# A recommendation tower on one core: the last 64 samples in one block, planned pauses of TensorE left empty, interactions and layers in a new order

## The chip, the core and the metric

The kernel runs on one core of a Trainium2 chip. The metric is device time of one launch in microseconds (us), the median of several runs. Below, TensorE is PE, VectorE DVE, ScalarE ACT, GpSimd POOL and SyncE SP, as in the profile.

## What is computed

512 samples, each with 26 table lookups (128 numbers each) and one dense row. All pairs of the 27 vectors of a sample are multiplied (351 dot products), and a small network follows.

```python
e = stack([tbl_f[ids[:, f]] for f in range(26)], axis=1)      # 512 x 26 x 128
combined = concatenate([e, r_dense_x[:, None, :]], axis=1)     # 512 x 27 x 128
z = einsum('bfd,bgd->bfg', combined, combined)[:, triu_i, triu_j]   # 512 x 351
h = concatenate([z, r_dense_x], axis=1)                        # 512 x 479
h = maximum(h @ W_top1 + b_top1, 0)                            # 479 x 512
h = maximum(h @ W_top2 + b_top2, 0)                            # 512 x 256
y = h @ W_top3                                                 # 256 x 1
```

## The kernel before

The samples' vectors are brought into `emb` (128 numbers on the partitions, 512 samples, 32 slots per sample) in two ways.

Ten features (`ONEHOT`) are read by matmul. Their tables are cut into 86 chunks of 128 rows. For each chunk VectorE makes a mask of 128 x 512 (which sample wants which row), ScalarE and VectorE split the table into a high and a low part, and TensorE multiplies both by the mask and adds into PSUM (`one_hot`). A piece, called "hot" in the plan, is two chunks, four matmuls; there are 43. When a feature is complete, ScalarE copies its sum to `emb` (`copy_hot`). Masks stand in a ring of 14 (`MASK_RING`), which VectorE refills as chunks get done.

The other 16 features are gathered. GpSimd issues 64 indirect DMAs of 128 rows each, 8 samples per DMA, into the ring `gathered` of 24. They are grouped in 18 steps (`STEP_AT`): steps 0 to 14 have four gathers each (32 samples), step 15 two, steps 16 and 17 one each. `transpose(k)` turns the rows of step k on TensorE into PSUM (`p_t`), and it first waits until all gathers of the step have landed (`gather_in[k]`). ScalarE copies them to `emb` (`copy_t`). `interact(k)` multiplies each sample's vectors by themselves into `p_z`, VectorE packs the product into `merged` (`merge(k)`).

For the network the samples are cut into blocks (`BLOCK_AT`): three of 128, one of 64, two of 32. The merged products of a block are spread to `z` by VectorE (`spread`, quadrants 0 and 1) and ScalarE (`spread_act`, quadrants 2 and 3), four copies per quadrant (`copy_to_z`). Then TensorE runs layer 1, VectorE and ScalarE take its output to `h1`, TensorE runs layer 2, ScalarE its output to `h2`, TensorE layer 3, ScalarE the result to `y`, and SyncE writes `y` out at the end. `TILES1` and `TILES2` say in how many column tiles a layer's output is cut.

SyncE loads ids and tables while the one-hot stage runs, then, after the last table, x, `second`, the dense rows, w1 (1 MB), w2 (0.5 MB), w3 and b2.

Each engine works off its own list in a fixed order. The lists come from a planner in the same file: `jobs()` gives each piece of work an engine, an estimated time, what it needs and, for some, a time before which it can't begin (`at`; for transposes that is `landing()`, when its gathers should have landed). `plan()` takes at each step the piece that can start first, and of equals the one with the longest work behind it. Where it sees a gap on TensorE it can put in `fill`, matmuls of zeros that nobody reads. The planner's times set the order only; at run time every step waits on its semaphores.

Of the kernel before, what the change touches and what calls it, by code (L numbers as in the profile page):

```python
# [5 lines left out]
F32 = mybir.dt.float32  # L6
# [6 lines left out]
P = 128  # L13
B = 512
# [22 lines left out]
STEPS = len(STEP_AT) - 1  # L37
GROUP = 4
PAIR = 2
PAIRED_STEPS = 8  # L40
# [34 lines left out]
def step_groups(k):  # L75
    return range(STEP_AT[k] * SAMPLES // GROUP, STEP_AT[k + 1] * SAMPLES // GROUP)
# [2 lines left out]
GROUPS_MAX = max(len(step_groups(k)) for k in range(STEPS))  # L79


PAIRED_GROUPS = step_groups(PAIRED_STEPS).start


def steps_for(samples):
# [20 lines left out]
def tower(nc, table, gather_ids, hot_tables, hot_ids, x_t, x_rows, second, w1, w2, b2, w3, out):  # L106
    with ExitStack() as ctx:
        def sb(name, shape, dt):
            return ctx.enter_context(nc.sbuf_tensor(name, shape, dt))
# [23 lines left out]

        x_sb = sb("x_sb", [D, B], F32)
        emb = sb("emb", [D, B, PAD], F32)
        merged_pairs = sb("merged_pairs", [P, PAIRED_GROUPS, PAIR, MERGED], F32)
        merged = sb("merged", [P, B // GROUP - PAIRED_GROUPS, MERGED], F32)
# [300 lines left out]
        def _(pe):  # L438
# [28 lines left out]
            def interact(k):  # L467
                if k == 0:
                    pe.wait_ge(hot_copied, NH)
                    pe.wait_ge(pad_ready, 1)  # L470
                    pe.wait_ge(x_copied, 1)
                if k >= Z_RING:
                    pe.wait_ge(second_merged, k - Z_RING + 1)
                pe.wait_ge(t_copied, k + 1)
                if k < PAIRED_STEPS:
# [13 lines left out]
                last.then_inc(inter_done, 1)  # L489
# [87 lines left out]
def jobs():  # L577


    pe, dve, act = "PE", "DVE", "ACT"  # L580
    out = {}

    def job(engine, time, needs, *key, at=0.0, count=0):
        out[key] = (engine, time, needs, at, count)

    for e in range(NH):
        job(act, 0.72, [("residue", e - TABLE_RING, 1)], "shift", e, at=IDS_AT + IDS_STEP * e)
        for h in range(2):
            n = HC[e] // 2
            job(act, 0.1 + 0.128 * n, [("residue", e - TABLE_RING, 1), ("hot", FIRST_CHUNK[max(e - TABLE_RING + 1, 0)] // HOT_PIECE - 1)],  # L590
                "high", e, h, at=TABLE_AT + TABLE_STEP * e)
            job(dve, 0.52 * n, [("shift", e), ("high", e, h), ("hot", (FIRST_CHUNK[e] + (h + 1) * n - MASK_RING - 1) // HOT_PIECE)], "residue", e, h, at=IDS_AT)
        job(act, 1.11, [("hot", FIRST_CHUNK[e + 1] // HOT_PIECE - 1)], "hot_copy", e)
    for i in range(PIECES_HOT):
        e, c = CHUNKS[(i + 1) * HOT_PIECE - 1]
        job(pe, 0.93, [("residue", e, int(c >= HC[e] // 2)), ("hot_copy", e - 2)], "hot", i, count=8)
    job(act, 1.2, [("high", NH - 1, 1)], "x_copy", at=48.0)
    for k in range(STEPS):
        n = len(step_gathers(k))
        job(pe, 0.125 * n, [("t_copy", k - T_RING)], "transpose", k, at=landing(STEP_AT[k + 1]), count=2 * n)  # L600
        job(act, 0.17 + 0.11 * n, [("transpose", k)], "t_copy", k)
        paired = k < PAIRED_STEPS
        job(pe, (0.24 if paired else 0.14) * n, [("t_copy", k), ("hot_copy", NH - 1), ("x_copy",), ("merge", k - Z_RING)], "interact", k, count=(16 if paired else 32) * n)
        job(dve, 0.22 + (0.145 if paired else 0.1) * n, [("interact", k)], "merge", k)
    for n in range(BLOCKS):
        size = block_samples(n)
        merges = [("merge", steps_for(BLOCK_AT[n + 1]) - 1)]
        for s in LOW_QUADRANTS:
            job(dve, 0.69 + 0.0045 * size, merges, "spread", n, s)
        for s in HIGH_QUADRANTS:  # L610
            job(act, 0.76 + 0.007 * size, merges, "spread_act", n, s)
        job(pe, LAYER_TIME[size, TILES1[n]], [("spread", n, LOW_QUADRANTS[-1]), ("spread_act", n, HIGH_QUADRANTS[-1]),
            ("layer1_low", n - L_RING), ("layer1_high", n - L_RING), ("interact", STEPS - 1) if n == BLOCKS - 2 else ("hot_copy", NH - 1)], "layer1", n, count=64 * TILES1[n])
        job(dve, 0.15 + 0.0042 * size, [("layer1", n), ("layer2", n - L_RING)], "layer1_low", n)
        job(act, 0.18 + 0.0034 * size, [("layer1", n), ("layer2", n - L_RING)], "layer1_high", n)
        job(pe, LAYER_TIME[size, TILES2[n]] / 2, [("layer1_low", n), ("layer1_high", n), ("layer3", n - 1) if n < BLOCKS - 1 else ("t_copy", STEPS - T_RING), ("y_out", y_of(n) - 1) if n < BLOCKS - 1 else None], "layer2", n, count=32 * TILES2[n])
        job(act, 0.36 + 0.0018 * size, [("layer2", n), ("layer3", n - L_RING)], "layer2_out", n)
        job(pe, 0.2, [("layer2_out", n)], "layer3", n, count=8)
    for i in range(len(Y_AT) - 1):
        job(act, 0.38, [("layer3", last_block_of_y(i))], "y_out", i)  # L620
    return out


def plan(fill_least=4, fill_time=0.225):


    todo = jobs()
# [108 lines left out]
```

## Time and profile before

| | us |
|---|---|
| median of 3 runs | 108.7 (108.56 to 109.25) |
| profiled execution, its own time | 108.99 |
| its span in the profile | 107.1 |
| TensorE busy | 99.9 |
| VectorE busy | 72.3 |
| ScalarE busy | 62.7 |
| GpSimd busy | 66.0 |

The span is the stretch from the first to the last record of the profile; the device time holds about 1.9 us more around it. "Idle before" in a row is the time in which the engine did nothing ahead of that row, and the name behind the arrow is what released it.

### The profile page before, as it was taken

How to read it: one execution, taken by the hardware profiler on the slowest of the kernel's cores; microseconds unless marked ns; L12 is line 12 of the kernel's file. 1: busy time of each engine (PE TensorE's matmuls, PEld its weight loads, DVE VectorE, ACT ScalarE, POOL GpSimd, SP SyncE). 2: the span in 40 equal slices, each digit the busy share in tenths (PEclk: the TensorE clock that was granted, in tenths of full speed). 3: DMA queues.
4: the chain of work that ended last, by engine and by line, in shares of the span. 5: the costliest groups of instructions: out<-in, count | busy, mean ns of one | idle time of the engine just before them, and what ended most of it. 6: DMA issues, size and time to landing. Idle time of an engine off the chain costs nothing.

```text
span 107.1 us, 3912 instructions
## 1 busy us (share of the span) xinstructions
PE 99.9 (93%) x1665; PEld 80.4 (75%) x1665; DVE 72.3 (68%) x201; ACT 62.7 (59%) x130; POOL 66.0 (62%) x72
## 2 busy tenths in 40 slices
PE   5999999999999999997979999999999998958991
PEld 2346688888788768875869988998887987937890
DVE  4659999999999999997008999712291057185410
ACT  5067796887969784812250686634278059629623
POOL 3277777777777788777777777777777772000000
PEclk9999999999999999999999999999999999999999
DMA  2799788578789767999322122122212121000000
GB/s 51 224 329 403 210 259 304 141 286 293 171 321 291 188 254 214 151 254 345 100 63 55 51 55 54 51 63 66 55 49 55 49 58 49 6 0 6 6 6 1
DMA packets 6187, 14.96 MB, mean 140 GB/s; under 512 B 1893, under 2 KB 2021, under 8 KB 6027
## 3 DMA queue, kind: packets, MB, share of 16 engines
q1 hardware_dynamic: 3978, 10.25, 29.4%
q0 software_dynamic: 2048, 4.20, 15.9%
q8 instruction: 13, 0.21, 0.8%
q10 hardware_dynamic: 144, 0.26, 0.7%
q14 instruction: 4, 0.03, 0.1%
HBM read 14.70 MB, written 0.00 MB: 137 GB/s over the span
## 4 chain that ended last, share of the span: by engine, by line
PE 46%; POOL 27%; issue 11%; DMA 8%; ACT 4%; DVE 3%; ACTq 0%
POOL gathered L288 27%; PE p L505 16%; DMA gathered<-in_table,row_ids 8%; PE p_z L480 7%; PE p L523 6%; PE p_z L486 6%; PE p_t L464 5%; DVE emb L295 2%; ACT z L223 2%; PE p L453 1%; PE p L449 1%; PE p L531 1%; PE p_z L540 1%; ACT emb L381 1%; PE p_t L523 1%
## 5 line engine op out<-in xcount | busy, mean ns | idle before, releaser
L288 POOL DMA_INDIRECT gathered<-in_table,row_ids x64 | 65.1, 1018 | 22.2 <-issue 18.6
L449 PE MATMUL p<-mask,high 128*128 128x512 f32 x86 | 34.5, 401 | 0.0
L453 PE MATMUL p<-mask,low 128*128 128x512 f32 x86 | 34.2, 397 | 0.1
L312 DVE TENSOR_SCALAR mask<-hot_shifted 128x512 fp32r<-128x512 f32 x86 | 32.2, 435 | 2.2 <-ACT hot_shifted L366 2.2
L453 PEld LDWEIGHTS p<-mask,low 128*128 128x128 f32 x86 | 16.2, 188 | 4.9 <-DVE low L321 1.6
L449 PEld LDWEIGHTS p<-mask,high 128*128 128x128 f32 x86 | 16.2, 188 | 3.0
L505 PE MATMUL p<-z,w_sb 128*64 128x128 f32 (+2 forms) x384 | 17.4, 248 | 1.1 <-issue 0.6
L505 PEld LDWEIGHTS p<-z,w_sb 128*64 128x64 f32 x384 | 16.4, 137 | 2.1 <-issue 1.5
L381 ACT COPY emb<-p 128x512 f32<-128x512 f32 x10 | 11.3, 1126 | 7.6 <-PE p L453 7.6
L377 ACT CAST high<-tab 128x512 fp32r<-128x512 f32 (+1 forms) x20 | 12.1, 651 | 5.1 <-DMA tab<-in_hot_table 5.1
L321 DVE TENSOR_TENSOR low<-tab,high 128x512 fp32r<-128x512 f32 (+1 forms) x20 | 14.4, 718 | 0.0
L337 DVE TENSOR_SCALAR h<-p 64x512 f32<-64x512 f32 (+2 forms) x6 | 3.0, 505 | 14.3 <-PE p L505 14.3
L386 ACT COPY emb<-p_t 128x512 f32<-128x512 f32 (+2 forms) x18 | 9.4, 535 | 4.7 <-PE p_t L464 4.5
L464 PE MATMUL p_t<-identity,gathered 128*128 128x128 f32 x64 | 10.2, 281 | 0.9 <-DMA gathered<-in_table,row_ids 0.9
L223 ACT COPY z<-merged 27x32 f32<-27x32 f32 (+3 forms) x32 | 9.2, 288 | 2.3 <-DVE merged L329 1.9
L464 PEld LDWEIGHTS p_t<-identity,gathered 128*128 128x128 f32 x64 | 7.1, 140 | 3.7 <-DMA gathered<-in_table,row_ids 1.5
L223 ACT COPY z<-merged_pairs 27x128 f32<-27x128 f32 (+1 forms) x16 | 6.3, 394 | 5.5 <-DVE merged_pairs L329 5.3
L366 ACT ACTIVATE hot_shifted<-hot_raw,chunk_row 128x512 f32<-128x512 int32 x10 | 7.2, 721 | 3.6 <-DMA hot_raw<-in_hot_ids 3.6
L480 PE MATMUL p_z<-emb 128*64 128x54 f32 x256 | 7.9, 223 | 0.7 <-ACT emb L381 0.7
L480 PEld LDWEIGHTS p_z<-emb 128*64 128x64 f32 x256 | 7.6, 138 | 1.1 <-ACT emb L381 0.9
L523 PE MATMUL p<-h,w_sb 128*64 128x128 f32 (+2 forms) x160 | 8.2, 255 | 0.0
L394 ACT ACTIVATE h<-p 64x512 f32<-64x512 f32 (+2 forms) x6 | 2.7, 450 | 9.3 <-PE p L505 9.3
(38 smaller groups left out, 72.4 us busy)
## 6 DMA issues: line engine op xcount, KB each, us to landing
tab<-in_hot_table SPq DMA_DIRECT2D x6, 512.0 KB, 4.0
hot_raw<-in_hot_ids SPq DMA_DIRECT2D x10, 256.0 KB, 5.2
tab<-in_hot_table SPq DMA_DIRECT2D x3, 640.0 KB, 4.2
gathered<-in_table,row_ids POOLq DMA_INDIRECT x64, 3.3
w_sb<-in_w SPq DMA_DIRECT2D x1, 1024.0 KB
w_sb<-in_w SPq DMA_DIRECT2D x1, 512.0 KB
tab<-in_hot_table ACTq DMA_DIRECT2D x1, 256.0 KB, 3.0
tab<-in_hot_table SPq DMA_DIRECT2D x1, 256.0 KB, 4.9
```

Source lines behind the costliest of these rows:

```text
L223: last = copy(dst[:, :, :, s], source[:, :, j * CQ:j * CQ + columns(j)])
L288: nc.gpsimd.indirect_dma_start(gathered[:, g % G_RING, :], None, table, bass.IndirectOffsetOnAxis(row_ids[:, g:g + 1], 0)).then_inc(gather ...
L312: nc.vector.tensor_scalar(mask[:, m % MASK_RING, :], hot_shifted[:, e % TABLE_RING, :], float(-c), None, ALU.is_equal).then_inc(mask_ready, 1)
L321: nc.vector.tensor_tensor(low[:, slot, half(e, h)], tab[:, slot, half(e, h)], high[:, slot, half(e, h)], ALU.subtract).then_inc(low_ready, 1)
L377: nc.scalar.copy(high[:, e % TABLE_RING, half(e, h)], tab[:, e % TABLE_RING, half(e, h)]).then_inc(high_ready, 1)
L381: nc.scalar.copy(emb[:, :, NG + e], p_1[:, e % 2, :]).then_inc(hot_copied, 1)
L449: nc.tensor.matmul(p_1[:, e % 2, :], high[:, slot, c * D:(c + 1) * D], mask[:, m % MASK_RING, :], start=(c == 0), stop=False)
L453: last = nc.tensor.matmul(p_1[:, e % 2, :], low[:, slot, c * D:(c + 1) * D], mask[:, m % MASK_RING, :], start=False, stop=(c == HC[e] - 1))
L464: last = nc.tensor.transpose(p_t[:, k % T_RING, i * P:(i + 1) * P], gathered[:, g % G_RING, :], identity[:])
L480: last = nc.tensor.matmul(p_z[64 * half:64 * half + 64, k % Z_RING, i * w:(i + 1) * w], emb[:, first:first + PAIR, :], emb[:, first:first ...
L505: last = nc.tensor.matmul(l1_columns(n, c, c + 1)[i:i + rows, 0], w1_sb[:, t, c * P + i:c * P + i + rows], z[:, t, BLOCK_AT[n]:BLOCK_AT[n ...
L523: last = nc.tensor.matmul(l2_columns(n, m)[i:i + rows], w2_sb[:, c, m * P + i:m * P + i + rows], h1[:, n % L_RING, c, 0:block_samples(n)], ...
```

## The change

The last two blocks of 32 samples become one of 64, in layers 1 to 3 and in the copies of y (`BLOCK_AT`, `Y_AT`), and the four column tiles of the last layer 2 become two. `fill` matmuls are planned only where the gap is at least nine of them long plus 0.3 us (before: four). The condition that layer 1 of the block before the last follows the last interaction goes. The planner's times are other ones, for gathers, transposes, interactions, merges and layers, and the order of the three lists changes with them. Which steps keep two interactions side by side is written as a range; the steps are the same, 0 to 7.

```diff
-BLOCK_AT = [0, 128, 256, 384, B - 2 * PAD, B - PAD, B]
+BLOCK_AT = [0, 128, 256, 384, B - 2 * PAD, B]
...
-Y_AT = [0, 256, B - PAD, B]
+Y_AT = [0, 256, B - 2 * PAD, B]
 TILES1 = [2] * BLOCKS
-TILES2 = [2] * (BLOCKS - 1) + [4]
+TILES2 = [2] * BLOCKS
...
-GATHER_AT, GATHER_STEP, GATHER_STEP_HOT, GATHER_LANDS = 4.4, 1.26, 1.42, 3.0
+GATHER_AT, GATHER_STEP, GATHER_STEP_HOT, GATHER_LANDS = 4.8, 1.245, 1.385, 2.7
-HANDOVER = 0.15
+HANDOVER = 0.13
-LAYER_TIME = {(128, 2): 3.5, (64, 2): 2.3, (32, 2): 2.3, (32, 4): 1.1}
+LAYER1_TIME = {(128, 2): 3.68, (96, 2): 2.9, (64, 2): 2.1, (32, 2): 2.07, (32, 4): 1.1, (64, 4): 2.1}
...
-        job(pe, 0.125 * n, [("t_copy", k - T_RING)], "transpose", k, at=landing(STEP_AT[k + 1]), count=2 * n)
+        job(pe, 0.15 * n, [("t_copy", k - T_RING)], "transpose", k, at=landing(STEP_AT[k + 1]), count=2 * n)
...
-            ("layer1_low", n - L_RING), ("layer1_high", n - L_RING), ("interact", STEPS - 1) if n == BLOCKS - 2 else ("hot_copy", NH - 1)], "layer1", n, count=64 * TILES1[n])
+            ("layer1_low", n - L_RING), ("layer1_high", n - L_RING), ("hot_copy", NH - 1)], "layer1", n, count=64 * TILES1[n])
...
-def plan(fill_least=4, fill_time=0.225):
+def plan(fill_least=9, fill_time=0.225):
```

The order that comes of it is shown at two places. Lines of the kernel after are numbered nine higher there. A row with `gather_in6` begins the transposes of step 6; the row with `hot_copied` among the mask matmuls is the first chunk of the tenth feature, chunk 76, which opens piece 38.

TensorE, end of the one-hot stage, kernel before: transposes 6 stand behind piece 39.

```order
L449 MATMUL p_1<-mask,high 128x512 [waits mask_ready,high_ready,hot_copied]
L453 MATMUL p_1<-mask,low 128x512 [waits low_ready]
...
L449 MATMUL p_1<-mask,high 128x512 [waits mask_ready]
L453 MATMUL p_1<-mask,low 128x512
L464 MATMUL p_t<-identity,gathered 128x128 [waits t_copied,gather_in6]
L464 MATMUL p_t<-identity,gathered 128x128 x3
```

The same stretch of TensorE's list in the kernel after, from the transposes to piece 38 (six mask matmuls of pieces 36 and 37 in the middle left out):

```order
L473 MATMUL p_t<-identity,gathered 128x128 [waits t_copied,gather_in6]
L473 MATMUL p_t<-identity,gathered 128x128 x3
L458 MATMUL p_1<-mask,high 128x512 [waits mask_ready]
L462 MATMUL p_1<-mask,low 128x512
L458 MATMUL p_1<-mask,high 128x512 [waits mask_ready,high_ready]
L462 MATMUL p_1<-mask,low 128x512 [waits low_ready]
...
L458 MATMUL p_1<-mask,high 128x512 [waits mask_ready,high_ready,hot_copied]
L462 MATMUL p_1<-mask,low 128x512 [waits low_ready]
```

Transposes 6 moved ahead of pieces 35 to 39. Transposes 7, which stood behind the last piece, now stand ahead of piece 40, and transposes 3 moved ahead by two pieces.

TensorE, end of the program, kernel before: `p_t` and `p_z` rows are transposes and interactions, `z,w1_sb` is layer 1, `h1,w2_sb` layer 2, `h2,w3_sb` layer 3.

```order
L505 MATMUL p_1<-z,w1_sb 64x64 x32
L486 MATMUL p_z<-emb 32x27 x48
L464 MATMUL p_t<-identity,gathered 128x128 x2
L531 MATMUL p_2<-h2,w3_sb 1x128 x2
L523 MATMUL p_2<-h1,w2_sb 64x64 x16
L486 MATMUL p_z<-emb 32x27 x16
L505 MATMUL p_1<-z,w1_sb 64x32 x32
L531 MATMUL p_2<-h2,w3_sb 1x64 x2
L505 MATMUL p_1<-z,w1_sb 64x32 x32
L523 MATMUL p_2<-h1,w2_sb 64x32 x16
L523 MATMUL p_t<-h1,w2_sb 32x32 x32
```

The same in the kernel after:

```order
L532 MATMUL p_2<-h1,w2_sb 64x128 x16
L495 MATMUL p_z<-emb 32x27 x16
L473 MATMUL p_t<-identity,gathered 128x128 x2
L514 MATMUL p_1<-z,w1_sb 64x64 x32
L495 MATMUL p_z<-emb 32x27 x16
L540 MATMUL p_2<-h2,w3_sb 1x128 x2
L532 MATMUL p_2<-h1,w2_sb 64x64 x16
L514 MATMUL p_1<-z,w1_sb 64x64 x32
L540 MATMUL p_2<-h2,w3_sb 1x64 x2
L532 MATMUL p_t<-h1,w2_sb 64x64 x16
```

Interactions 14 and 15 and the transposes moved ahead of layer 1 of block 3, the last interactions ahead of layers 3 and 2 of the blocks before, and one layer 1 of 64 samples stands where two of 32 stood. On ScalarE the transposed copy of step 12 (`copy_t`) moved ahead of the spreads of block 2, and the transposed copy of step 6 ahead of x's copy.

## Rows read from the trace of the kernel before

**Rows 1.** Page: busy time of TensorE, and its granted clock in 40 slices

```profile
PE 99.9 (93%) x1665; PEld 80.4 (75%) x1665; DVE 72.3 (68%) x201; ACT 62.7 (59%) x130; POOL 66.0 (62%) x72
...
PEclk9999999999999999999999999999999999999999
```

**Rows 2.** Timeline, TensorE: start us, us, engine, line, operation, [idle before]

```profile
44.80 0.39 PE L449 MATMUL p<-mask,high 128*128 128x512 f32 x1
...
49.24 0.39 PE L453 MATMUL p<-mask,low 128*128 128x512 f32 x1
50.31 0.66 PE L464 MATMUL p_t<-identity,gathered 128*128 128x128 f32 x4 [0.68 <-DMA gathered<-in_table,row_ids]
50.73 0.48 PE L449 MATMUL p<-mask,high 128*128 128x512 f32 x1
...
54.82 6.74 PE L480 MATMUL p_z<-emb 128*64 128x54 f32 x224 [0.67 <-ACT emb L381]
```

**Rows 3.** Gather 27 and w1, issue and us to landing; all gathers, median

```profile
41.76 1.09 POOL L288 DMA_INDIRECT gathered<-in_table,row_ids  x1 [0.30 <-issue]
...
42.13 0.42 SPq L266 DMA_DIRECT2D w_sb<-in_w  x1
...
gathered<-in_table,row_ids POOLq DMA_INDIRECT x1, 8.5
...
gathered<-in_table,row_ids POOLq DMA_INDIRECT x64, 3.3
```

**Rows 4.** DMA queues, 44 to 46 us, then 46 to 48 us: packets, MB, share

```profile
q0 software_dynamic: 6, 0.01, 3.5%
...
q1 hardware_dynamic: 70, 0.53, 88.5%
```

**Rows 5.** Timeline, ScalarE: the copy of the last one-hot sum

```profile
53.75 1.02 ACT L381 COPY emb<-p 128x512 f32<-128x512 f32 x1 [2.15 <-PE p L453]
```

**Rows 6.** Timeline, TensorE, from interaction 11 to the last interaction

```profile
76.68 0.98 PE L486 MATMUL p_z<-emb 128*32 128x27 f32 x64
...
80.45 1.24 PE L540 MATMUL p_z<-blank 128*128 128x512 bf16 x5
81.64 3.75 PE L505 MATMUL p<-z,w_sb 128*64 128x128 f32 x64
...
90.97 2.09 PE L505 MATMUL p<-z,w_sb 128*64 128x64 f32 x64 [0.38 <-issue]
...
95.01 0.32 PE L486 MATMUL p_z<-emb 128*32 128x27 f32 x14 [1.07 <-issue]
...
95.62 0.60 PE L531 MATMUL p<-h,w_sb 128*1 128x128 f32 x4
96.15 1.15 PE L523 MATMUL p<-h,w_sb 128*64 128x64 f32 x32
97.23 0.46 PE L486 MATMUL p_z<-emb 128*32 128x27 f32 x32
```

**Rows 7.** Timeline, ScalarE, then VectorE: spreads, outputs, last copy, last merge

```profile
78.33 3.21 ACT L223 COPY z<-merged 27x128 f32<-27x128 f32 x8 [0.85 <-DVE merged L329]
...
88.47 2.40 ACT L223 COPY z<-merged 27x64 f32<-27x64 f32 x8 [1.02 <-DVE merged L329]
...
98.11 0.52 ACT L405 ACTIVATE h<-p,b_sb 128x64 f32<-128x64 f32 x2
...
105.35 0.17 ACT L413 COPY y<-p_t 1x32 f32<-1x32 f32 x1 [0.16 <-PE p_t L531]
...
93.16 0.42 DVE L337 TENSOR_SCALAR h<-p 64x256 f32<-64x256 f32 x1 [2.79 <-PE p L505]
...
98.17 0.19 DVE L329 COPY_PREDICATED merged<-second_sb,p_z 128x26 f32<-128x26 int32 x1
```

**Rows 8.** Timeline, TensorE, the start of the program

```profile
1.19 5.10 PE L544 MATMUL p<-blank 128*128 128x512 bf16 x12 [1.19 <-DVE blank L294]
6.12 2.75 PE L540 MATMUL p_z<-blank 128*128 128x512 bf16 x12
```

More of the change, by code:

```diff
@@ L39 @@
 PAIR = 2
-PAIRED_STEPS = 8
+PAIRED = range(0, 8)
 HALF = SLOTS // 2
@@ L79, with single_group @@
 GROUPS_MAX = max(len(step_groups(k)) for k in range(STEPS))
-PAIRED_GROUPS = step_groups(PAIRED_STEPS).start
+PAIRED_GROUPS = range(step_groups(PAIRED.start).start, step_groups(PAIRED.stop).start)
+def single_group(g):
+    return g if g < PAIRED_GROUPS.start else g - len(PAIRED_GROUPS)
 def steps_for(samples):
@@ L135, in tower @@
         emb = sb("emb", [D, B, PAD], F32)
-        merged_pairs = sb("merged_pairs", [P, PAIRED_GROUPS, PAIR, MERGED], F32)
-        merged = sb("merged", [P, B // GROUP - PAIRED_GROUPS, MERGED], F32)
+        merged_pairs = sb("merged_pairs", [P, len(PAIRED_GROUPS), PAIR, MERGED], F32)
+        merged = sb("merged", [P, B // GROUP - len(PAIRED_GROUPS), MERGED], F32)
         second_sb = sb("second_sb", [P, GROUPS_MAX, PAIR, HALF], I32)
@@ L195, in step_columns @@
             count = len(step_groups(k))
-            if k < PAIRED_STEPS:
+            if k in PAIRED:
                 both = p_z[:, k % Z_RING, 0:count * PAIR * SLOTS].rearrange("p (g s c) -> p g s c", g=count, s=PAIR)
@@ L201, in step_merged @@
         def step_merged(k, end):
-            if k < PAIRED_STEPS:
-                return merged_pairs[:, step_groups(k).start:step_groups(k).stop, :, 0:end]
-            return merged[:, step_groups(k).start - PAIRED_GROUPS:step_groups(k).stop - PAIRED_GROUPS, 0:end]
+            if k in PAIRED:
+                first = step_groups(k).start - PAIRED_GROUPS.start
+                return merged_pairs[:, first:first + len(step_groups(k)), :, 0:end]
+            first = single_group(step_groups(k).start)
+            return merged[:, first:first + len(step_groups(k)), 0:end]
         def step_second(k):
-            if k < PAIRED_STEPS:
+            if k in PAIRED:
                 return second_sb[:, 0:len(step_groups(k))]
@@ L215, in copy_to_z @@
             first, end = BLOCK_AT[n] // GROUP, BLOCK_AT[n + 1] // GROUP
-            if end <= PAIRED_GROUPS:
-                source = merged_pairs[32 * s:32 * s + SLOTS, first:end, s % PAIR]
+            if first in PAIRED_GROUPS:
+                source = merged_pairs[32 * s:32 * s + SLOTS, first - PAIRED_GROUPS.start:end - PAIRED_GROUPS.start, s % PAIR]
             else:
-                source = merged[32 * s:32 * s + SLOTS, first - PAIRED_GROUPS:end - PAIRED_GROUPS]
+                source = merged[32 * s:32 * s + SLOTS, single_group(first):single_group(first) + end - first]
             for j in range(4):
@@ L474, in interact @@
                 pe.wait_ge(t_copied, k + 1)
-                if k < PAIRED_STEPS:
+                if k in PAIRED:
                     w = PAIR * SLOTS
@@ L563 @@
 TABLE_AT, TABLE_STEP, IDS_AT, IDS_STEP = 6.0, 3.2, 5.6, 2.5
-GATHER_AT, GATHER_STEP, GATHER_STEP_HOT, GATHER_LANDS = 4.4, 1.26, 1.42, 3.0
+GATHER_AT, GATHER_STEP, GATHER_STEP_HOT, GATHER_LANDS = 4.8, 1.245, 1.385, 2.7
 HOT_UNTIL = 50.0
-HANDOVER = 0.15
+HANDOVER = 0.13
 FETCH_RATE, FETCH_AHEAD = 72.0, 350
-LAYER_TIME = {(128, 2): 3.5, (64, 2): 2.3, (32, 2): 2.3, (32, 4): 1.1}
+LAYER1_TIME = {(128, 2): 3.68, (96, 2): 2.9, (64, 2): 2.1, (32, 2): 2.07, (32, 4): 1.1, (64, 4): 2.1}
+LAYER2_TIME = {(128, 2): 1.95, (96, 2): 1.5, (64, 2): 1.15, (32, 2): 1.13, (32, 4): 0.76}
 def landing(gathers):
@@ L599, in jobs @@
         n = len(step_gathers(k))
-        job(pe, 0.125 * n, [("t_copy", k - T_RING)], "transpose", k, at=landing(STEP_AT[k + 1]), count=2 * n)
+        job(pe, 0.15 * n, [("t_copy", k - T_RING)], "transpose", k, at=landing(STEP_AT[k + 1]), count=2 * n)
         job(act, 0.17 + 0.11 * n, [("transpose", k)], "t_copy", k)
-        paired = k < PAIRED_STEPS
-        job(pe, (0.24 if paired else 0.14) * n, [("t_copy", k), ("hot_copy", NH - 1), ("x_copy",), ("merge", k - Z_RING)], "interact", k, count=(16 if paired else 32) * n)
-        job(dve, 0.22 + (0.145 if paired else 0.1) * n, [("interact", k)], "merge", k)
+        paired = k in PAIRED
+        job(pe, (0.24 if paired else 0.16) * n, [("t_copy", k), ("hot_copy", NH - 1), ("x_copy",), ("merge", k - Z_RING)], "interact", k, count=(16 if paired else 32) * n)
+        job(dve, 0.22 + (0.16 if paired else 0.105) * n, [("interact", k)], "merge", k)
     for n in range(BLOCKS):
@@ L611, in jobs @@
             job(act, 0.76 + 0.007 * size, merges, "spread_act", n, s)
-        job(pe, LAYER_TIME[size, TILES1[n]], [("spread", n, LOW_QUADRANTS[-1]), ("spread_act", n, HIGH_QUADRANTS[-1]),
-            ("layer1_low", n - L_RING), ("layer1_high", n - L_RING), ("interact", STEPS - 1) if n == BLOCKS - 2 else ("hot_copy", NH - 1)], "layer1", n, count=64 * TILES1[n])
+        job(pe, LAYER1_TIME[size, TILES1[n]], [("spread", n, LOW_QUADRANTS[-1]), ("spread_act", n, HIGH_QUADRANTS[-1]),
+            ("layer1_low", n - L_RING), ("layer1_high", n - L_RING), ("hot_copy", NH - 1)], "layer1", n, count=64 * TILES1[n])
         job(dve, 0.15 + 0.0042 * size, [("layer1", n), ("layer2", n - L_RING)], "layer1_low", n)
         job(act, 0.18 + 0.0034 * size, [("layer1", n), ("layer2", n - L_RING)], "layer1_high", n)
-        job(pe, LAYER_TIME[size, TILES2[n]] / 2, [("layer1_low", n), ("layer1_high", n), ("layer3", n - 1) if n < BLOCKS - 1 else ("t_copy", STEPS - T_RING), ("y_out", y_of(n) - 1) if n < BLOCKS - 1 else None], "layer2", n, count=32 * TILES2[n])
-        job(act, 0.36 + 0.0018 * size, [("layer2", n), ("layer3", n - L_RING)], "layer2_out", n)
-        job(pe, 0.2, [("layer2_out", n)], "layer3", n, count=8)
+        job(pe, LAYER2_TIME[size, TILES2[n]], [("layer1_low", n), ("layer1_high", n), ("layer3", n - 1) if n < BLOCKS - 1 else ("t_copy", STEPS - T_RING), ("y_out", y_of(n) - 1) if n < BLOCKS - 1 else None], "layer2", n, count=32 * TILES2[n])
+        job(act, 0.42 + 0.0016 * size, [("layer2", n), ("layer3", n - L_RING)], "layer2_out", n)
+        job(pe, 0.25 + 0.0017 * size, [("layer2_out", n)], "layer3", n, count=8)
     for i in range(len(Y_AT) - 1):
-        job(act, 0.38, [("layer3", last_block_of_y(i))], "y_out", i)
+        job(act, 0.15 + 0.0008 * (Y_AT[i + 1] - Y_AT[i]), [("layer3", last_block_of_y(i))], "y_out", i)
     return out
-def plan(fill_least=4, fill_time=0.225):
+def plan(fill_least=9, fill_time=0.225):
     todo = jobs()
```

## The prediction

> **What bounds the kernel now.** I read the busy shares first, then TensorE's own timeline, then what released it. TensorE (PE in the rows) is busy 93% of the span, and the row of granted clocks shows the full one in all 40 slices [rows 1]. So I follow that engine and treat the others as feeders. Its timeline has three stretches.
>
> In the first, to 53.7 us, it multiplies one-hot masks by tables, 43 pieces of four matmuls, with a group of transposes of gathered rows put in here and there. The look at the second half of that stretch is what decides this case. The transposes of step 6 start at 50.31 us after 0.68 us of idle time, and what they waited for is a gather landing, not an engine [rows 2]. The gather is the last of the step's four: issued at 41.76 us and 8.5 us on the way [rows 3]. Right behind it SyncE issued the 1 MB of w1 at 42.13 us, then w2. From 44 to 46 us the gather queue gets 3.5% of the 16 DMA engines, and from 46 to 48 us only the hardware queue moves anything, at 88.5% [rows 4]. So these four rows of `gathered` are complete at about 50.27 us, and nothing that TensorE does sets this: it hangs on SyncE's and GpSimd's queues.
>
> The second stretch begins at 54.82 us, when ScalarE has copied the last one-hot sum (1.02 us, from 53.75) [rows 5]. From there TensorE runs interactions and layers practically without a hole until 90.6 us. The third stretch, the tail, has holes of 0.38 and 1.07 us and ends in a chain: spreads of the last samples, layer 1, 2, 3, copy of y [rows 6, 7].
>
> **Part 1: transposes of step 6 ahead of pieces 35 to 39.** The order shows that transposes 6 now stand five pieces earlier, transposes 7 three pieces earlier (and transposes 3 two). The first matmul of piece 35 (chunk 70) begins at 44.80 us [rows 2]. That is where TensorE now meets transposes 6, and it stops there until the gather has landed, at 50.31. Five pieces that used to run while the gather was under way stand behind it. They take 49.24 + 0.23 - 44.80 = 4.67 us (20 matmuls, the last starting at 49.24, so 4.44/19 = 0.23 us apart) [rows 2]. In the kernel before, transposes 7 lay under the wait for the last one-hot copy; ahead of piece 40 they are on the path, 0.42 us (50.31 to 50.73) [rows 2]. So interaction 0 starts 4.67 + 0.42 = 5.09 us later, at 59.9 us.
>
> Is anything queued behind that wait that makes it worse? ScalarE now has transposed copy 6 ahead of x's copy, and the one-hot copy of the ninth feature behind both. It gets free at about 51.6, x's copy takes 1.2, and that one-hot copy can't begin before chunk 75 is done at 53.5 us: hidden. VectorE goes on making masks until its ring of 14 is full; only the last two masks and the last residue wait for pieces 35 and 36, and they are due at piece 40, four pieces later: hidden. GpSimd's gathers run on (24 buffers ahead), so no later gather is late. If transposes 3, moved up by two pieces, wait some tenths for their gather, the wait at transposes 6 swallows that.
>
> **Part 2: the pause and the clock.** TensorE stands still for 5.3 us (44.97 to 50.31); the longest hole in the kernel before is 1.07 us, so no row shows what follows such a pause in mid-run. The nearest rows are the start, after TensorE had done nothing: 12 matmuls of 512 columns took 5.10 us, 0.425 each, the next 12 took 2.75 us, 0.229 each [rows 8]. 512 columns at 1.2 GHz are 0.427 us and at 2.4 GHz 0.213, so the first row is the lower level and the second the upper, though the row of granted clocks reads full there too. If the pause sends the clock back to the lower level for as long as at the start (1.19 to about 6.1 us), that costs 4.9 x (1 - 0.229/0.425) = 2.26 us. If the clock holds, it costs 0. I take 2.26: the state at the start is the only row with a long idle time before it. The Trainium skill, "TensorE: Matmul & The Clock Gate", Part 1, says that the throttled state is the default and activity releases it; a long pause would then put it back. No run here has shown it in mid-run.
>
> **Part 3: second stretch and tail.** From interaction 0 to the end of interaction 11 (77.66 us) TensorE's list is the same but for VectorE's spread and merge 8 changing places, which nobody waits for. Everything is late by the shift, so 82.75 us. Then:
>
> - The five filling matmuls go, 1.08 us (80.45, 1.24 long, next at 81.64). Layer 1 of block 2 didn't wait for them but for spreads. These end at 78.33 + 3.21 = 81.54 [rows 6, 7], so the fill alone is no gain. What gains is that transposes 13 and interaction 12 now stand ahead of that layer; of their 1.4 us (a group of four transposes takes 0.6 [rows 2], an interaction step of four gathers some 0.8) about 1.1 fills the old pause. ScalarE now has transposed copy 12 (0.6) ahead of the spreads, which begin 0.67 after interaction 11 at the earliest and last 3.21: they end 0.6 + 0.65 + 3.21 = 4.5 us after interaction 11, while the work ahead of the layer sums to 4.3 us. A wait of 0.25 takes the place of the 1.08.
> - The hole of 0.38 ahead of layer 1 of block 3 goes, since interactions 13 and 14 now stand well ahead of it.
> - The hole of 1.07 us inside interaction 15 [rows 6] is "issue": TensorE waited for no engine, and dense runs of short matmuls stand ahead of it. In the new order 64 matmuls of layer 2 come between interactions 14 and 15. I take the hole as gone, and keep 1.07 as the other bound.
> - Layer 3 and layer 2 of the neighbouring block (0.53 + 1.08) [rows 6] used to run ahead of the last interactions, now behind them, in the shade of the last spreads.
>
> The last interaction therefore ends at 97.69 + 5.09 - 1.08 + 0.25 - 0.38 - 1.07 - 1.61 = 98.9 us, the clock left out. From here the last block of 64 is a chain. Merges 16 and 17: 0.67 (97.69 to 98.36) [rows 7]. Then ScalarE's two spreads, which before were 8 copies of 32 columns for the very last block, and are now of 64: the row of block 3 gives 2.40 [rows 7]. Layer 1 of 64 samples 2.09 [rows 6], its output 0.42 [rows 7], layer 2 at 1.08, its output 0.5, layer 3 at 0.3, y 0.2, and handovers of some 0.05 each, 0.4 in all: 98.9 + 0.67 + 2.40 + 2.09 + 0.42 + 1.08 + 0.5 + 0.3 + 0.2 + 0.4 = 107.0 us at the end of y's copy. Before that was 105.52 of a span of 107.1 [rows 7], so 1.58 us follow it: a span of 108.5. In short, of the 5.09 us the new order wins back about 3.6, and TensorE idles some 1.5 us in front of the last layer 1, where before two layers of 32 overlapped their spreads. One layer-1 pass of 2.06 saved is spent there.
>
> **The sum.** The profiled execution took 108.99 us for a span of 107.1, 1.9 around it, and lies 0.3 above the median. With the clock kept: 108.5 + 1.9 - 0.3 = 110.1 us. With the clock lost for a while: 108.5 + 2.26 = 110.8, so **112.4 us**. That is my forecast.
>
> **Rivals.**
> (a) The stop is there, the clock holds or falls for a short time only: 110.1 us, 1.3% slower. For it: no row shows the clock falling in mid-run. The way back may also be short, since the mask matmuls behind the stop are dense.
> (b) The gathers land in time, and the kernel is **faster**. One mechanism: the 8.5 us is a chance of this execution, and gather 27 normally takes the 3 to 4 us of its neighbours in the quiet stretches (median 3.3 over all 64) [rows 3]. It would land at 45.1, TensorE would hardly stop at 44.8, and interaction 0 would start at 54.4 (54.82 - 0.84 of stop + 0.42). That is 5.5 us earlier than above: 103.0 us of span, with 0.4 us for the last gathers, which then bind, 103.4, so 105.0 us. It decides at about 48.5 us: if the gather lands before that, the new order is the better one. The rows on the queues speak against it: w1 and w2 are 1.5 MB whatever the run, and the gather queue's share falls for four microseconds, not for one packet. The Trainium skill, "DMA: Bandwidth & Descriptors", section on the anatomy of one DMA, says that each DMA engine takes turns between the queues it has work for, packet by packet; by that a gather would get its turn beside w1 and land early, and the 3.5% here contradicts it unless w1's packets are very long.
> (c) A hole of issue time as before stays or a second appears in the tail, or the span's estimate of the last spreads is short: up to 1.1 us on top, 113.5.
> (d) The stop is partly real, landing at 48 to 49 us with the clock kept: 108 to 109.5, no change that can be measured.
>
> **How the numbers follow.** Stop with the clock lost: 0.52 (case c, the hole or the tail on top, is 0.1 of it). Stop with the clock kept: 0.28. Landing somewhat earlier, no change: 0.09. Gathers in time: 0.11. About 1% is what a measurement of this kernel tells from no change. Slower by over 1% (above 109.8): 0.52 and most of 0.28, 0.79. Within 1%: 0.09 and the low end of case a, 0.10. Faster: 0.11. The range takes in case a with an error of 0.8 us below, and case c with the same above: 109.3 to 114.2.
>
> **What would show it.** In the profile after: transposes 6 at about 50.3 us with some 5 us of idle time ahead, released by the DMA of gathers; mask matmuls 0.23 us apart behind it (clock kept) or 0.43 (lost); interactions from 59.9 or 62.2 us; no fill; about 1.5 us of idle time ahead of the last layer 1. It would be wrong above all if w1 came at another time against gather 27, or if TensorE reached transposes 6 later than 44.8.

## The result and the profile after

| | before | after |
|---|---|---|
| median of 4 runs, us | 108.78 (108.56 to 109.25) | 113.1 (111.34 to 113.69) |
| profiled execution, its span, us | 107.1 | 111.8 |
| mean granted clock of TensorE | 1.0 | 0.969 |

The kernel became slower. The ratio is 1.0276 (95% interval 1.0218 to 1.0334). It is made from the two runs of the kernel after that lie within 1.5% of its fastest (111.34 and 112.55), as comparisons here always are. The four runs (113.69, 111.34, 113.66 and 112.55) have mean clocks of 0.969, 0.984, 0.969 and 0.969; with the stop filled (below) the runs lie 0.4 us apart, so most of this spread comes with the stop. By the medians the loss is 4.0%.

TensorE's timeline in the kernel after, around transposes 6. Columns as in [rows 2]: start, duration, operation, idle time before.

```profile
44.67 0.39 PE L462 MATMUL p<-mask,low 128*128 128x512 f32 x1
50.59 1.12 PE L473 MATMUL p_t<-identity,gathered 128*128 128x128 f32 x4 [5.53 <-DMA gathered<-in_table,row_ids]
51.36 0.78 PE L458 MATMUL p<-mask,high 128*128 128x512 f32 x1
51.93 0.63 PE L462 MATMUL p<-mask,low 128*128 128x512 f32 x1
52.36 0.63 PE L458 MATMUL p<-mask,high 128*128 128x512 f32 x1
...
56.13 0.40 PE L462 MATMUL p<-mask,low 128*128 128x512 f32 x1
56.36 0.40 PE L458 MATMUL p<-mask,high 128*128 128x512 f32 x1
...
58.21 0.60 PE L473 MATMUL p_t<-identity,gathered 128*128 128x128 f32 x4
...
62.66 6.74 PE L489 MATMUL p_z<-emb 128*64 128x54 f32 x224 [1.10 <-ACT emb L390]
```

Where [rows 2] had 0.68 us of idle time, 5.53 us stand now, with the same releaser: the gather. What is new is the durations behind it. Mask matmuls start 0.43 us apart (51.93 to 52.36) until about 55.8 us, then 0.23 apart. The windows of the same stretch give the clock (columns: stretch; its length; busy time of TensorE, of its weight loads, of VectorE, ScalarE and GpSimd, each with the number of instructions; granted clock as a share of the full one; DMA share; GB/s):

```profile
49.00:50.00 1.00, 0.00 (x0) 0.00 (x0) 0.00 (x0) 0.00 (x0) 0.77 (x1) 0.60 1.01 377
50.00:51.00 1.00, 0.41 (x2) 0.41 (x3) 0.00 (x0) 0.00 (x0) 0.70 (x2) 0.50 1.01 305
53.00:54.00 1.00, 1.00 (x3) 0.78 (x3) 0.57 (x3) 0.33 (x1) 1.00 (x1) 0.50 0.23 66
56.00:58.00 2.00, 2.00 (x10) 1.61 (x10) 0.00 (x0) 1.11 (x1) 1.62 (x2) 0.99 0.24 66
```

The clock went from the upper level to half, 1.2 GHz, while TensorE stood still, and stayed there until about 56 us, through 5.4 us of work. Two gathers' landing times, 27 (issued at 41.84) and 28 (43.23), the answer to [rows 3]:

```profile
gathered<-in_table,row_ids POOLq DMA_INDIRECT x1, 8.7
...
gathered<-in_table,row_ids POOLq DMA_INDIRECT x1, 7.6
```

The tail, which answers to [rows 6]:

```profile
90.12 3.71 PE L514 MATMUL p<-z,w_sb 128*64 128x128 f32 x64 [0.29 <-ACT z L232]
...
99.34 2.08 PE L514 MATMUL p<-z,w_sb 128*64 128x64 f32 x64
101.36 0.46 PE L495 MATMUL p_z<-emb 128*32 128x27 f32 x32
101.63 0.60 PE L540 MATMUL p<-h,w_sb 128*1 128x128 f32 x4
102.16 1.15 PE L532 MATMUL p<-h,w_sb 128*64 128x64 f32 x32
105.12 2.08 PE L514 MATMUL p<-z,w_sb 128*64 128x64 f32 x64 [1.81 <-DVE z L232]
```

And ScalarE's last spreads and last copy, with VectorE's last spreads, which answer to [rows 7]:

```profile
102.62 2.39 ACT L232 COPY z<-merged 27x64 f32<-27x64 f32 x8 [0.71 <-DVE merged L338]
...
110.03 0.20 ACT L422 COPY y<-p_t 1x64 f32<-1x64 f32 x1 [0.47 <-PE p_t L540]
...
102.62 1.78 DVE L232 COPY z<-merged 27x64 f32<-27x64 f32 x8
```

The fill of [rows 6] is gone and 0.29 us of waiting stands in its place; neither the hole of 0.38 nor that of 1.07 is there. In front of the last layer 1 TensorE waits 1.81 us. The row puts that down to VectorE, which is done at 102.62 + 1.78 = 104.40; ScalarE's spreads end at 102.62 + 2.39 = 105.01, and the layer starts at 105.12. It needed both, and by these times ScalarE came last. From the first interaction to the end of y's copy the kernel before took 105.52 - 54.82 = 50.70 us, the one after 110.23 - 62.66 = 47.57. So the new tail is worth 3.1 us, and the stretch before it lost 62.66 - 54.82 = 7.84.

### The profile page after: what moved, and what is told of

Its sections match the earlier page's. It is cut to its first block, busy times and chain, and to the rows that moved or that the text cites. A ratio compares the mean times of both kernels' runs of the same rounds, so it can differ in the third digit from the quotient of the medians.

```text
span 111.8 us, 3609 instructions
## 1 busy us (share of the span) xinstructions
PE 97.6 (87%) x1527; PEld 79.0 (71%) x1527; DVE 70.6 (63%) x192; ACT 60.8 (54%) x119; POOL 66.2 (59%) x72
## 4 chain that ended last, share of the span: by engine, by line
PE 44%; POOL 26%; issue 10%; DMA 8%; DVE 5%; ACT 5%; DVEq 0%; ACTq 0%
POOL gathered L297 26%; PE p L514 14%; DMA gathered<-in_table,row_ids 8%; PE p_z L489 7%; PE p_t L473 5%; PE p_z L495 5%; PE p L458 4%; PE p L462 4%; PE p L532 3%; ACT z L232 3%; DVE emb L304 2%; DVE z L232 2%; PE p_t L532 1%; ACT emb L390 1%; DVE h L346 1%
## 5 line engine op out<-in xcount | busy, mean ns | idle before, releaser
L458 PE MATMUL p<-mask,high 128*128 128x512 f32 x86 | 35.9, 417 | 0.0
L462 PE MATMUL p<-mask,low 128*128 128x512 f32 x86 | 35.0, 407 | 0.7 <-DVE low L330 0.7
L462 PEld LDWEIGHTS p<-mask,low 128*128 128x128 f32 x86 | 17.0, 198 | 4.8 <-DVE low L330 1.4
L458 PEld LDWEIGHTS p<-mask,high 128*128 128x128 f32 x86 | 17.0, 198 | 3.5
L514 PE MATMUL p<-z,w_sb 128*64 128x128 f32 (+1 forms) x320 | 15.3, 254 | 2.1 <-DVE z L232 1.8
L514 PEld LDWEIGHTS p<-z,w_sb 128*64 128x64 f32 x320 | 14.4, 137 | 2.7 <-DVE z L232 1.9
L346 DVE TENSOR_SCALAR h<-p 64x512 f32<-64x512 f32 (+1 forms) x5 | 2.9, 576 | 12.5 <-PE p L514 12.5
L336 DVE COPY merged_pairs<-p_z 128x224 f32<-128x224 f32 x8 | 3.1, 386 | 9.6 <-PE p_z L489 9.3
L232 ACT COPY z<-merged 27x64 f32<-27x64 f32 (+2 forms) x24 | 7.8, 323 | 1.0 <-DVE merged L338 0.7
L403 ACT ACTIVATE h<-p 64x512 f32<-64x512 f32 (+1 forms) x5 | 2.5, 507 | 10.0 <-PE p L514 10.0
```

The costliest lines, as they stand in the source:

```text
L458: nc.tensor.matmul(p_1[:, e % 2, :], high[:, slot, c * D:(c + 1) * D], mask[:, m % MASK_RING, :], start=(c == 0), stop=False)
L462: last = nc.tensor.matmul(p_1[:, e % 2, :], low[:, slot, c * D:(c + 1) * D], mask[:, m % MASK_RING, :], start=False, stop=(c == HC[e] - 1))
L514: last = nc.tensor.matmul(l1_columns(n, c, c + 1)[i:i + rows, 0], w1_sb[:, t, c * P + i:c * P + i + rows], z[:, t, BLOCK_AT[n]:BLOCK_AT[n ...
```

## The experiments

Each kernel ran beside the kernel before on the same chip (medians of 108.92, 108.99 and 109.09 us in three sets, each set on another chip). My theory was that of the forecast, with the clock now seen: the stop at transposes 6 plus the lower clock behind it is the loss. The rivals: the loss is in the new tail, or the gather is late for another reason than w1.

### The transposes put back

```diff
+move(PE_ORDER, ("transpose", 6), ("hot", 40))
+move(PE_ORDER, ("transpose", 7), ("interact", 0))
+move(ACT_ORDER, ("t_copy", 6), ("t_copy", 7))
+move(ACT_ORDER, ("t_copy", 7), ("spread_act", 0, 2))
```

> The kernel after, with the transposes of steps 6 and 7 and ScalarE's copies of them put back where the kernel before has them; all the rest of the change stays. If the stop at transposes 6 (with the clock that falls in it) is the whole loss, interactions begin at about 54.8 us again instead of 62.7, and the tail gains its 3.1 us: about 113.1 - 7.8 = 105.2 us. If the loss lay in the new tail (one block of 64, no filling matmuls), it would stay near 112 to 113.

Measured: 107.51 us (106.86 to 108.32), ratio 0.9846 (0.9752 to 0.9941). The same kernel again, in another set:

> The kernel after with transposes 6 and 7 put back, the same kernel as before under this edit, in more rounds: 107.5 us, 1 to 1.5% under the kernel before. It had holes of 0.93 us for a gather and 1.96 us with no engine behind it; if these are a fixed cost of running ahead of gathers and instructions, they are here again.

Measured: 106.98 us (106.67 to 107.32), ratio 0.9805 (0.9761 to 0.9848). With transposes 6 and 7 and their copies put back, the rest of the change is 1.5 and 2.0% faster than the kernel before, in two sets. So the loss lies in the place of these transposes, and the new tail is no loss. But 107.0 is not 105.2, although interactions began at 54.28 us, half a microsecond ahead of the 54.8 that I expected. The timeline of that second set shows what came instead:

```profile
49.78 0.66 PE L473 MATMUL p_t<-identity,gathered 128*128 128x128 f32 x4 [0.32 <-DMA gathered<-in_table,row_ids]
...
54.28 6.75 PE L489 MATMUL p_z<-emb 128*64 128x54 f32 x224 [0.67 <-ACT emb L390]
...
80.95 0.66 PE L473 MATMUL p_t<-identity,gathered 128*128 128x128 f32 x4 [1.00 <-DMA gathered<-in_table,row_ids]
...
89.76 0.25 PE L495 MATMUL p_z<-emb 128*32 128x27 f32 x3 [0.96 <-issue]
```

TensorE now reaches transposes 13 a microsecond before their gathers, and inside interaction 14 it stands 0.96 us (1.96 in the first set) for nothing that the profile names. The kernel after, which was 8 us late there, has neither. 1.0 + 0.96 us of the gain in front went this way in that profile (0.93 + 1.96 in the first set's). One of the ten runs of this kernel (108.32 us) has a mean clock of 0.979; it was not profiled, so where its clock fell is not shown.

### w1 later

```diff
+            sp.wait_ge(gather_in[7], 16 * len(step_gathers(7)))
             sp.dma_start(w1_sb[:], w1).then_inc(dense_in, 16)
```

> The kernel after, its order unchanged, but SyncE issues w1 and all behind it only when the gathers of step 7 have landed. If w1 and w2 on the DMA engines are what holds gather 27 back, it lands some 3.5 us after its issue, at about 45.5, the stop shrinks from 5.5 us to under 1 and the clock stays up: interactions at about 54.5 to 55, 105 us. If gather 27 is late for another reason (GpSimd, the table's memory), the stop stays and so does the time, 113.

Measured: 109.92 us (107.80 to 111.15, 10 runs), ratio 1.0032 (0.9975 to 1.009); by the medians it is 0.9% slower than the kernel before. The profiled execution took 107.8, with the clock at the upper level throughout:

```profile
47.43 0.65 PE L474 MATMUL p_t<-identity,gathered 128*128 128x128 f32 x4 [2.45 <-DMA gathered<-in_table,row_ids]
...
56.92 6.74 PE L490 MATMUL p_z<-emb 128*64 128x54 f32 x224 [1.10 <-ACT emb L391]
```

The direction was right and the size wrong: gather 27 needed 5.6 us instead of 8.7, not the 3.5 I expected. With w1 out of the way the four gathers behind it took 4.2, 3.2, 2.6 and 2.6 us; in the kernel after they took 7.6, 6.8, 5.6 and 5.2. So w1 and w2 are part of gather 27's delay, 3.1 us between these two profiles; how much it is varies, since with both loads beside it gather 27 took from 6.0 to 8.8 us in the profiles of the other kernels. The ten runs fall in two groups: four at 107.8 to 109.0 with a mean clock of 1.0, six at 109.8 to 111.2 with 0.984. The stop of 2.45 us belongs to a run that kept the clock. How long the stop was in the six that lost it is not known, as they were not profiled.

### Everything behind the tables later

```diff
+            sp.wait_ge(gather_in[6], 16 * len(step_gathers(6)))
             sp.dma_start(x_sb[:], x_t).then_inc(x_in, 16)
...
+            sp.wait_ge(gather_in[7], 16 * len(step_gathers(7)))
             sp.dma_start(w1_sb[:], w1).then_inc(dense_in, 16)
```

> The kernel after, order unchanged; SyncE issues x and all behind it only when the gathers of step 6 have landed, and w1 only when those of step 7 have. With w1 alone late, gather 27 still took 5.6 us, beside the loads of x, second and the dense rows. If those are the rest of its delay, it now lands some 3.6 us after issue, at 45.4; the stop is under 1 us, the clock holds in every run, and the runs lie close together at 106 to 107.5 us, the tail's own holes included. If gather 27 still lands at 47, the time stays at 108 to 110 and keeps its two levels.

Measured: 108.04 us (107.56 to 109.68), ratio 0.9888 (0.9796 to 0.9979).

```profile
gathered<-in_table,row_ids POOLq DMA_INDIRECT x1, 2.6
...
45.32 0.60 PE L475 MATMUL p_t<-identity,gathered 128*128 128x128 f32 x4
...
52.56 0.66 PE L475 MATMUL p_t<-identity,gathered 128*128 128x128 f32 x4 [2.08 <-DMA gathered<-in_table,row_ids]
```

The first row is gather 27, issued at 42.04 us: with no load beside it, it lands after 2.6 us. Transposes 6 start without any wait, in the order of the kernel after: all of gather 27's delay was the loads, and what w1 and w2 had left was x, `second` and the dense rows. So GpSimd and the table's memory are ruled out as its cause. The loads then fall on step 7 instead, which waits 2.08 us, and the runs were above the 106 to 107.5 us that I expected. The fourth run (109.68) has a mean clock of 0.984; it was not profiled. With the loads out of its way the new order is 1.1% faster than the kernel before; this is no more than the transposes put back give beside the loads.

### The stop alone, in the kernel before

```diff
+move(PE_ORDER, ("transpose", 6), ("hot", 35))
+move(ACT_ORDER, ("t_copy", 6), ("x_copy",))
```

> The kernel before, with only transposes 6 moved ahead of piece 35 and ScalarE's copy of them ahead of x's copy. The stop alone by my theory: + 4.67 us for the five pieces behind it and about + 2.7 for the lower clock, so 108.8 + 7.4 = 116.2 us. If the tail of the kernel before has slack that takes up a shift (its fill of 1.1 and its holes), less: down to 113.

Measured: 114.91 us (112.99 to 115.97), ratio 1.0562 (1.0462 to 1.0662). The move alone costs 6 us of median, somewhat less than the 7.4 I expected. The profiled execution was the fastest (112.99), and its stop was short (last two rows: windows as above, and a hole in the tail that is used below):

```profile
48.25 0.94 PE L464 MATMUL p_t<-identity,gathered 128*128 128x128 f32 x4 [3.06 <-DMA gathered<-in_table,row_ids]
...
48.50:51.50 3.00, 3.00 (x10) 2.46 (x9) 1.47 (x5) 1.60 (x2) 2.39 (x3) 0.50 0.98 347
...
99.10 0.32 PE L486 MATMUL p_z<-emb 128*32 128x27 f32 x14 [1.07 <-issue]
```

So the landing of gather 27 moves from profile to profile, from 48.2 us here to 50.6 in the kernel after, though the loads are issued within 0.2 us of the same time. Here the clock fell at about 48.5 us, when TensorE had just begun to work again, and was back after 3 us instead of the kernel after's 5.4 us of work. Slack in the tail took up nothing: interactions begin 58.92 - 54.82 = 4.1 us later than in the kernel before, and the last layer 3 starts 109.13 - 105.04 = 4.1 us later. A shorter stop and a shorter time at the lower clock make the difference to what I expected, in this profile at least.

### Matmuls of zeros in the stop

```diff
+PE_ORDER.insert(PE_ORDER.index(("transpose", 6)), ("fill", 0, 23))
```

> The kernel after with 23 filling matmuls of zeros (5.3 us) right ahead of transposes 6, into PSUM that nobody uses then. The stop stays as long as it is, but TensorE works in it. By my theory the clock keeps its upper level behind it, matmuls of masks 0.23 us apart at once, and 2.5 to 2.8 us come back: 110.3 us. If the clock's fall were due to something else, or cost nothing on the path, the time stays at 112.5 to 113.

Measured: 110.38 us (110.24 to 110.64), ratio 1.0122 (1.0058 to 1.0187), as expected to a tenth.

```profile
45.21 5.14 PE L549 MATMUL p_z<-blank 128*128 128x512 bf16 x23
50.19 0.60 PE L473 MATMUL p_t<-identity,gathered 128*128 128x128 f32 x4
50.54 0.47 PE L458 MATMUL p<-mask,high 128*128 128x512 f32 x1
...
55.21 0.60 PE L473 MATMUL p_t<-identity,gathered 128*128 128x128 f32 x4
...
59.65 6.75 PE L489 MATMUL p_z<-emb 128*64 128x54 f32 x224 [1.10 <-ACT emb L390]
...
gathered<-in_table,row_ids POOLq DMA_INDIRECT x1, 6.7
```

TensorE computes nothing of use for as long as in the kernel after, but it doesn't stand still, and 2.7 us of median come back, with runs 0.4 us apart instead of 2.4. From transposes 6 to transposes 7 it is 55.21 - 50.19 = 5.02 us here and 58.21 - 50.59 = 7.62 in the kernel after: the lower clock cost 2.6. Of the 7.84 us by which the kernel after is late, 7.84 - 2.60 = 5.24 are left for the stop. In the kernel with zeros interactions begin 59.65 - 54.82 = 4.83 us late, but that is set by the 23 matmuls: its gather 27, the last row, was issued at 41.83 and landed after 6.7 us, at 48.5, so that the zeros kept TensorE some 1.7 us longer than the gather did. With half as many matmuls of zeros (12 for 23):

> The kernel after with 12 filling matmuls (2.7 us) ahead of transposes 6 instead of 23, so that TensorE still stands still for about 2.9 us. In the kernel with w1 late a pause of 2.45 us cost the clock in some runs and not in others. Expected here as well: some runs at 110.4 with the full clock, others up to 2.7 us longer with a mean clock of 0.98 to 0.97. If only the full pause counts, all at 110.4.

Measured: 111.9, 108.9, 111.7 and 110.7 us, with clocks of 0.98, 1.0, 0.984 and 1.0. The profile of the first (columns as in the windows above):

```profile
50.46 0.66 PE L473 MATMUL p_t<-identity,gathered 128*128 128x128 f32 x4 [2.75 <-DMA gathered<-in_table,row_ids]
...
57.12 0.60 PE L473 MATMUL p_t<-identity,gathered 128*128 128x128 f32 x4
```

```profile
50.00:51.00 1.00, 0.54 (x5) 0.54 (x6) 0.00 (x0) 0.00 (x0) 0.74 (x1) 1.00 1.10 333
51.00:52.00 1.00, 1.00 (x5) 0.80 (x4) 0.08 (x1) 0.84 (x2) 0.70 (x2) 0.55 0.54 161
```

Here the clock fell at about 51 us, half a microsecond after TensorE had begun to work again. From transposes 6 to transposes 7 it is 57.12 - 50.46 = 6.66 us, 1.64 more than with the clock kept: the price of a fall is not always 2.6. The two groups are there, and the 108.9 is lower than any run with 23. A gather that lands early would make the stop shorter here, which a long list of zeros can't use; that run was not profiled, so this reading is not shown.

### The tail

Interaction 14 moved to interaction 15, merge 14 with it, on top of the transposes put back:

```diff
+move(PE_ORDER, ("interact", 14), ("interact", 15))
+move(DVE_ORDER, ("merge", 14), ("merge", 15))
```

> The kernel after with transposes 6 and 7 put back, and interaction 14 moved behind layer 2 of block 2, next to interaction 15 (merge 14 behind the spread beside it). With the transposes back alone, TensorE had a hole of 1.96 us inside interaction 14 in which it waited for no engine. If that hole comes from several steps of short matmuls in a row outrunning the supply of instructions, it shrinks or moves, and the time falls to 105.5 to 107. If the supply is late by the clock and not by density, a hole of about 2 us stands elsewhere and the time stays at 107.5.

Measured: 108.04 us (107.39 to 108.68), ratio 0.9883 (0.9807 to 0.996).

```profile
89.98 0.44 PE L473 MATMUL p_t<-identity,gathered 128*128 128x128 f32 x2 [2.04 <-DMA gathered<-in_table,row_ids]
...
92.25 1.06 PE L495 MATMUL p_z<-emb 128*32 128x27 f32 x96
...
95.93 0.57 PE L514 MATMUL p<-z,w_sb 128*64 128x64 f32 x11 [0.53 <-issue]
```

Nothing was won. A hole of 2.04 us stands at nearly the same time as the one of 1.96, now at a place that has a gather to blame, and a new one of 0.53 appears, while 96 short matmuls in a row at 92.25 us have no hole. That speaks against density of short matmuls just before the hole. Time alone doesn't set it either. Within one order the hole keeps its place in the list: it stands ahead of the last 3 matmuls of interaction 14 in all three profiles with the transposes back and nothing else moved in TensorE's list (at 90.29, 89.76 and 88.98 us), and ahead of the last 14 of interaction 15 both in the kernel before (95.01) and in the kernel with the stop alone, where everything is 4.1 us later (99.10); in the kernel before without its filling matmuls it is the last 9. What causes it (a late supply of instructions is one candidate) stays open.

The last 64 samples as two blocks of 32 again:

```diff
-BLOCK_AT = [0, 128, 256, 384, B - 2 * PAD, B]
+BLOCK_AT = [0, 128, 256, 384, B - 2 * PAD, B - PAD, B]
-Y_AT = [0, 256, B - 2 * PAD, B]
+Y_AT = [0, 256, B - PAD, B]
-TILES2 = [2] * BLOCKS
+TILES2 = [2] * (BLOCKS - 1) + [4]
```

> The kernel after with transposes 6 and 7 put back and the last 64 samples again in two blocks of 32 (four column tiles in the last layer 2), under the new planner's times. My theory: one block of 64 saves a layer-1 pass of 2.06 us and spends most of it waiting 1.8 us for spreads, so the two are close, 107 to 108.5. If the block of 64 were the gain of the change, this is 2 us slower, 109.5.

Measured: 108.73 us (108.28 to 109.27), ratio 0.9972 (0.9939 to 1.0005), against 107.51 (0.9846) and 106.98 (0.9805) for the block of 64 in the two other sets. The planner orders the rest of the tail anew too, so the 1.2 to 1.7 us are those of the block together with its order, compared across sets. It is a bit more than I expected, less than the 2.06 us of a layer 1.

The kernel before without its five filling matmuls:

```diff
-def plan(fill_least=4, fill_time=0.225):
+def plan(fill_least=9, fill_time=0.225):
```

> The kernel before without the five filling matmuls (1.1 us) at 80.5 us. Layer 1 of block 2 waited for spreads that end at 81.54, so the pause stays and nothing is won; a pause of 1.1 us is short against those after which the clock fell. Expected 108.9, no change. If the short pause let the clock fall, 110 or more.

Measured: 108.94 us (108.38 to 109.70), ratio 0.9981 (0.9936 to 1.0026): no change.

```profile
81.73 3.71 PE L505 MATMUL p<-z,w_sb 128*64 128x128 f32 x64 [1.35 <-DVE z L223]
```

A pause of 1.35 us stands where the fill was, and all ten runs kept the clock.

### Both together

> Transposes 6 and 7 put back, and SyncE issues w1 only when the gathers of step 6 have landed. This takes away what is left of the wait at transposes 6 (0.4 us), so interactions begin at about 53.9 instead of 54.3. If the tail is bound by gathers and by the hole without a releaser, as the kernel with the transposes back shows, those 0.4 us come back as a longer wait there and the time is the same, 107.5. If TensorE's work bounds the tail, 107.1.

The edit is the one on w1 above with step 6 in place of step 7, on top of the transposes put back. Measured: 106.76 us (106.53 to 108.11), ratio 0.9815 (0.9756 to 0.9873). Transposes 6 wait for nothing:

```profile
49.45 0.60 PE L474 MATMUL p_t<-identity,gathered 128*128 128x128 f32 x4
54.22 0.66 PE L474 MATMUL p_t<-identity,gathered 128*128 128x128 f32 x4 [1.43 <-DMA gathered<-in_table,row_ids]
54.80 6.74 PE L490 MATMUL p_z<-emb 128*64 128x54 f32 x224
```

but transposes 7 wait 1.43 us, so that interactions begin at 54.80 and not at the expected 53.9, and the time can't be told from 106.98. The run of 108.11 has a mean clock of 0.984. The plain version with the transposes put back is faster than both kernels and is the one to keep.

## Why the prediction came out as it did

The forecast was 112.4 us, the median is 113.1. Point by point:

- **The stop.** Forecast: TensorE meets transposes 6 at 44.80 and waits until 50.31. Measured: last matmul started at 44.67, transposes at 50.59. The mechanism held: the gather's landing is set by the loads on the DMA queues, which the order doesn't touch (2.6 us without them). That the landing came within 0.3 us of the forecast is in part luck, as other profiles have it at 48.2 and 48.5. Its price, 5.09 us on the start of the interactions, is 5.24 in the profile.
- **The clock.** Forecast: 2.26 us if it falls as at the start of the program, taken as likelier than 0. Measured: it fell in all four runs, 2.6 us in the profiled one, 2.7 by the medians with and without zeros. That the clock falls was right; the size was luck in part. The start of the program [rows 8] gave 4.9 us at half pace, this trace has 5.4 us of work at the lower level, but the profile of the stop alone has 3 and the one with 12 matmuls of zeros lost only 1.64 us. By its mean clock (an estimate, 2 x (1 - clock) x span) the run at 0.984 spent about 3.5 us at half clock, those at 0.969 about 6.9. The Trainium skill ("TensorE: Matmul & The Clock Gate", Part 1) says that the throttled state is the default and activity releases it. The trace agrees: half clock at 49.2 us, in the stop, and the upper level again at about 56, after 5.4 us of work.
- **Together** they were forecast at 7.35 us of lateness; 7.84 were measured, 0.15 of the difference in the stop and 0.34 in the clock.
- **The tail.** Forecast: about 3.6 us won back. Measured: 3.13. The wait for the spreads of block 2 was right (0.25 forecast, 0.29 measured), and both holes are gone. But the reason I gave for the hole of 1.07 is not borne out: with the same order there and the transposes put back, a hole of 0.96 or 1.96 us stands inside interaction 14. That the kernel after has none is luck; its cause is open. What I undersized is the chain of the last block: from the last interaction to the end of y's copy I had 107.0 - 98.9 = 8.1 us, and the profile has 110.23 - 101.82 = 8.41. The rest lies in steps of a tenth.
- **Rival (b), gathers in time.** Its mechanism, chance, fell: gather 27 took 8.5 us in the kernel before, 8.7 in the one after, 6.7 with the zeros and 5.6 without w1, and never the 3 to 4 of its neighbours while loads stood beside it; with none beside it, it took 2.6. What is true of it is that the landing moves by two microseconds between profiles. Its price was wrong: it gave 105.0 us, and the kernels whose transposes 6 hardly stop ran at 107 to 108. I had costed the gathers that then bind at 0.4 us; the wait for transposes 13 and the hole cost 2.0 and 2.9 us with the transposes back, and the wait at transposes 7 cost 2.08 with all loads late. The Trainium skill ("DMA: Bandwidth & Descriptors", section "Queues, rings and completion order", not the one that the forecast names) says that a DMA engine takes turns between its queues, packet by packet. What the forecast made of that, an early landing beside w1, did not come: the four gathers behind gather 27 took 5.2 to 7.6 us beside the loads of w1 and w2 and 2.6 to 4.2 without them, and the measurement decides.
- **Not foreseen:** that the time spreads (111.3 to 113.7). The mean clock varies between the four runs, and the landing varies between profiles.

## What to carry to other kernels

Before an instruction is moved ahead on the engine that bounds the kernel, look up when its data land in the trace, beside the traffic that runs then, not by the average latency: a planner that put gathers at 2.7 us after issue was 6 us wrong for the one gather that shared the DMA engines with the weights. A stop of TensorE can cost twice, once as time and once as clock, as it did here after 2.75, 3.06 and 5.53 us in profiled runs; where it can't be avoided, matmuls of zeros can be worth their place, as the 23 here won 2.7 us back. And a kernel made faster early meets the next queue: interactions that began 62.66 - 54.28 = 8.4 us earlier gave 6.1 us of median, and 2.0 went into a wait for a gather and a hole.

## What the runs showed of the hardware

- In the profiled executions TensorE's clock kept its upper level after idle times of 1.35, 2.08 and 2.45 us and fell to half with those of 2.75, 3.06 and 5.53 us. With those of 2.75 and 3.06 us it fell only after TensorE had begun to work again, 0.6 us after at the most. Once fallen, it stayed at half through 3 to 5.4 us of work; where the price could be read, it was 1.6 and 2.6 us.
- A gather of 64 KB that was under way together with 1.5 MB of weights and the loads ahead of them took 6.0 to 8.8 us to land in the profiles; with these weights issued later 5.6 and 5.9, with all those loads later 2.6.
- TensorE stands for 0.5 to 2 us in the tail without any releaser in the profile. Within one order of the list this hole keeps its place in the list when the time shifts. Its cause is open.
